# Edges, block counts, degrees, projection and the fetching of pairs prepared in one stage

## The chip, the cores and the metric

The kernel runs on one core of a Trainium2 chip. The core has TensorE for matrix products (PE in the profile; PEld is its loading of weights), VectorE (DVE), ScalarE (ACT), GpSimd (POOL) and SyncE (SP), which here only issues DMAs. POOL and ACT can issue DMAs too. The metric is the device time of one execution in microseconds (us): the median of three runs of the kernel before is 5550.05 us (5543.01 to 5557.91).

## The reference

A graph network works on 3125 nodes with 256 features and 53125 edges, sorted by target. Four layers follow one another; each normalizes the nodes, sends messages along the edges, and adds what arrives to the nodes. Only the first layer and what prepares it are touched here:

```python
def gcn(h, row, col, ew, W, ...):       # edges and self-loops
    deg  = segment_sum(ew_sl, row_sl)   # a weighted degree of the sources
    dinv = where(deg > 0, rsqrt(deg), 0)
    norm = dinv[row_sl] * ew_sl * dinv[col_sl]
    xw   = h @ W                        # projection of the nodes
    h7   = segment_sum(xw[col_sl] * norm[:, None], row_sl) + b
h = relu(layernorm(x));  x = x + mlp(gcn(h, ...))
# three more layers: a second GCN, three attention layers, an edge attention
```

## The kernel before, in words

A program is a row of *stages*. A stage (`class Stage`) has its own buffers and semaphores and holds one list of instructions for each engine, written out by hand; engines wait for one another by semaphores. All engines meet at a stage's end, after which its semaphores are cleared by POOL. The nodes stand as 25 blocks (NB) of 128 rows. The edges stand as 128 partitions of 418 (T), each edge as 8 numbers (`c.pack`: source, target, type, weight, three attributes, a one), so that one field of neighbouring edges lies 32 bytes apart.

Ahead of the first layer stand four stages.

1. `constants` makes small tables; POOL clears 3.2 MB (`c.blank`).
2. `load_edges` (L150 to L292). SP loads edges, nodes and a weight, stores the packed edges as `edge_rows`, and clears four tables of sums in memory with `c.blank` (L193 to L196). DVE packs the edges, takes the nodes' statistics (L224), and counts for 26 limits how many targets lie under the limit (L241, with an accumulated sum per partition). ACT normalizes the blocks (L255) and drains PE; PE turns each block (L278) and multiplies it by the weight (L289), and behind all blocks sums the counts over the partitions (L292).
3. `source_degrees` (L309 to L455). From the counts DVE works out where each of 232 *pairs* (256 edges that belong to one block of targets) begins (L366 to L393). SP, ACT and POOL then fetch each pair from `edge_rows` into one partition of `c.raw` (`fetch_pairs`, in lots of eight; 14 lots by SP, 8 by ACT, 7 by POOL). Beside it the degree is summed in 38 lots of 11 tiles: DVE marks the low and high part of each source (L405, L407) and multiplies 7 of the 11 tiles by the weight (L410), ACT multiplies the other 4 (L435), PE adds up the products (L450). Three buffers of marks go round: DVE waits until the lot three before it is used.
4. `load_pairs` (L458 to L570). Of the fetched pairs tables and masks are made. SP loads small weights, stores `source_rows`, four `field_rows` and last the masks (`mask_rows`, 116 partitions of 10 KB, L490), and awaits all of it at the stage's end (L492).

Then `spread_sum` (L829 and following) runs for 116 quads: SP loads a broadcast of `source_rows` for each (`L0s_wide`, L879, all eight buffers at the start), DVE compares with it (L905), PE mixes, ACT copies, POOL adds the rows to memory with one indirect DMA for each of 464 tiles (L866).

Of the kernel before, what the change touches and what calls it, by code (L numbers as in the profile page):

```python
# [5 lines left out]
I32 = mybir.dt.int32  # L6
# [142 lines left out]

def load_edges(nc, c, a):  # L150


    with Stage(nc, "edges") as st:
        ints = [st.sb(f"int{k}", [P, T], I32) for k in range(3)]
        weight, attr = st.sb("weight", [P, T]), st.sb("attr", [P, T, 3])
        junk = st.sb("junk", [P, T])
        less = st.sb("less", [P, NB + 1])
# [3 lines left out]
        mean, var, gap, shift = (st.sb(x, [P, NB]) for x in ("mean", "var", "gap", "shift"))  # L161
        total = st.ps("total", [P, NB + 1])
        flips = [st.ps(f"flips{s}", [P, 512]) for s in range(2)]
        product = [st.ps(f"product{s}", [P, 512]) for s in range(2)]
        cleared, landed, packed, counted, summed, stored = (
# [3 lines left out]
                                "turned_ready", "product_ready", "taken"))  # L169
        block = st.block()  # L170
# [4 lines left out]
        def _(sp):  # L175
            sp.wait_ge(cleared, 1)
            for to, source, w_of in ((ints[0], a["src"], 1), (ints[1], a["dst"], 1), (ints[2], a["edge_type_3"], 1),
                                     (weight, a["edge_weight"], 1), (attr, a["edge_attr_3"], 3)):
                flat = source if w_of == 1 else source.rearrange("e k -> (e k)")
                to = to[:, :] if w_of == 1 else to[:, :, :].rearrange("p t k -> p (t k)")  # L180
                rows = flat[0:whole * T * w_of].rearrange("(p t) -> p t", t=T * w_of)
                rest = flat[whole * T * w_of:E * w_of].rearrange("(p t) -> p t", p=1)
                sp.dma_start(to[0:cut, :], rows[0:cut, :]).then_inc(landed, 16)
                sp.dma_start(to[cut:whole, :], rows[cut:whole, :]).then_inc(landed, 16)
                sp.dma_start(to[whole:whole + 1, 0:(E - whole * T) * w_of], rest).then_inc(landed, 16)
            full = N // P * P
            sp.dma_start(c.x[:, 0:NB - 1, :], a["x"][0:full, :].rearrange("(b p) d -> p b d", p=P)).then_inc(x_landed, 16)
            sp.dma_start(c.x[0:N - full, NB - 1, :], a["x"][full:N, :]).then_inc(x_landed, 16)
# [8 lines left out]
            sp.wait_ge(stored, 16)  # L197

        @block.vector
        def _(dve):  # L200
# [14 lines left out]
            dve.memset(c.pack[:, :, 7], 1.0)  # L215
            dve.wait_ge(landed, 15 * 16)
# [4 lines left out]
            dve.wait_ge(packed, 1)  # L221
            dve.wait_ge(x_landed, 32)
# [23 lines left out]
        @block.scalar  # L246
        def _(act):
            def drain(t):
                act.wait_ge(flipped, t + 1)
                wait(act, product_ready, t - 2)  # L250
                act.activation(turned[t % 3][:, :, :], flips[t % 2][:, 0:2 * P].rearrange("p (k e) -> p k e", k=2), ACT.Copy
                               ).then_inc(turned_ready, 1)

            def normalized(t):
                act.activation(c.h[:, t, :], c.x[:, t, :], ACT.Relu, bias=shift[:, t:t + 1], scale=gap[:, t:t + 1]  # L255
                               ).then_inc(normed, 1)

            act.wait_ge(safe, 1)
            act.activation(gap[:, :], var[:, :], ACT.Sqrt).then_inc(rooted, 1)
            act.wait_ge(shifted, 1)  # L260
            normalized(0)
            normalized(1)
            drain(0)
            for t in range(NB):
                if t + 2 < NB:
                    normalized(t + 2)
                if t + 1 < NB:
                    drain(t + 1)
                act.wait_ge(product_ready, t + 1)
                act.activation(c.q[:, t, :], product[t % 2][:, 0:D], ACT.Copy).then_inc(taken, 1)  # L270

        @block.tensor
        def _(pe):
            def flip(t):
                pe.wait_ge(normed, t + 1)
                wait(pe, turned_ready, t - 1)
                for k in range(2):
                    last = pe.transpose(flips[t % 2][:, k * P:(k + 1) * P], c.h[:, t, k * P:(k + 1) * P], c.ident[:, :])  # L278
                last.then_inc(flipped, 1)

            pe.wait_ge(w_landed, 16)
            flip(0)
            for t in range(NB):
                if t + 1 < NB:
                    flip(t + 1)
                pe.wait_ge(turned_ready, t + 1)
                wait(pe, taken, t - 1)
                for k in range(2):
                    last = pe.matmul(product[t % 2][:, 0:D], turned[t % 3][:, k, :], w[:, k, :], start=k == 0, stop=k == 1)  # L289
                last.then_inc(product_ready, 1)  # L290
            pe.wait_ge(counted, NB + 1)
            pe.matmul(total[:, :], c.ones[:, :], less[:, :], start=True, stop=True).then_inc(summed, 1)  # L292


def fetch_pairs(nc, eng, engine, c, landed, lots):

    K = 8
    for i in range(K * lots.start, K * lots.stop, K):
        _, starts = nc.values_load_multi_w_load_instructions(
            c.start_i[0:1, i:i + K], engines=[engine], min_val=0, max_val=E,  # L300
            skip_runtime_bounds_check_because="the table of starts holds none above E")
        for k in range(K):
            j = i + k
            eng.dma_start(c.raw[j % CH:j % CH + 1, j // CH, :, :].rearrange("p e f -> p (e f)"),
                          c.edge_rows[bass.ds(starts[k], PAIR), :].rearrange("(a e) f -> a (e f)", a=1)
                          ).then_inc(landed, 16)


def source_degrees(nc, c):  # L309


    C, SHARE = 11, 4
    BY_SP, BY_ACT, BY_POOL = range(0, 14), range(14, 22), range(22, NPR // 8)
    LO = 64
    HI = NP // LO
    with Stage(nc, "degrees") as st:
        size, size_i, nothing = st.sb("size", [P, NB]), st.sb("size_i", [P, NB], I32), st.sb("nil", [P, NB])
        offset, step = st.sb("offset", [P, NB + 1]), st.sb("step", [P, NB + 1])
        turn_i, turn = st.sb("turn_i", [CH, 2], I32), st.sb("turn", [CH, 2])
        reached, stepped = st.sb("reached", [CH, 2, NB + 1]), st.sb("stepped", [CH, 2, NB + 1])  # L320
        place = st.sb("place", [CH, 2, 2])
        along = st.sb("along", [CH, 2, 2, CH])
        high_i, high, low = st.sb("high_i", [P, T], I32), st.sb("high", [P, T]), st.sb("low", [P, T])
        lows = [st.sb(f"lows{h}", [P, C, LO]) for h in range(3)]
        highs = [st.sb(f"highs{h}", [P, C, HI]) for h in range(3)]
        total = st.sb("total", [HI, 3 * LO])
        full, seen = st.sb("full", [P, NB]), st.sb("seen", [P, NB])
        sums, degree = st.ps("sums", [HI, 512]), st.ps("degree", [P, 512])
        rows = st.ps("rows", [P, 512])
        done, numbered, spread_out, tables_ready, split, marked, hot, used, tallied, joined, safe, rooted = (  # L330
            st.sem(x) for x in ("done", "numbered", "spread_out", "tables_ready", "split", "marked", "hot", "used",
                                "tallied", "joined", "safe", "rooted"))
        landed, act_landed, pool_landed, laid, scaled = (
            st.sem(x) for x in ("landed", "act_landed", "pool_landed", "laid", "scaled"))
        block = st.block()

        @block.sync
        def _(sp):
            sp.wait_ge(tables_ready, 1)
            fetch_pairs(nc, sp, mybir.EngineType.SP, c, landed, BY_SP)  # L340
            sp.wait_ge(landed, 16 * 8 * len(BY_SP))
            sp.wait_ge(act_landed, 16 * 8 * len(BY_ACT))
            sp.wait_ge(pool_landed, 16 * 8 * len(BY_POOL))
            sp.wait_ge(c.blanked, 32 * KT)
# [2752 lines left out]
```

## Time and profile before

| what | value |
|---|---|
| median of three runs | 5550.05 us |
| profiled execution: its own time | 5545.85 us |
| profiled execution: its span | 5544.2 us |
| busy in the span: PE, PEld, DVE, ACT, POOL | 4197.0, 3343.1, 3813.0, 1625.0, 3340.8 us |
| the four preparing stages | 0 to 209 us of the span |
| DMA, mean | 173 GB/s |

Busy time is what an engine's instructions took; the time that it waited stands as "idle before" with what ended it ("releaser"). The profiled execution is a single one, 1.65 us of which lie outside its span. The shares of busy time are means over stages with different limits, so the stretch that is changed is read by itself, in order of time.

### The profile page before, as it was taken

The numbers are of one execution on the slowest core, as the hardware profiler recorded it, in microseconds if no ns is written. First come the engines' busy times: TensorE is split into PE (matmuls) and PEld (weight loads), VectorE is DVE, ScalarE is ACT, GpSimd is POOL, SyncE is SP. The second block draws the span as 40 slices with busy tenths as digits, with TensorE's granted clock in tenths as the row PEclk, the third lists the DMA queues.
The fourth block names the chain that finished last, engine by engine and source line by source line (L and its number), as shares of the span: only waits on it lengthen the run. The fifth ranks groups of instructions, "written<-read, shape, count | busy, mean of one in ns | idle before, by whom it ended". The sixth has DMA issues, their size and how long they took to land. (4 is left out here: it accounts for less than half of the span.)

```text
span 5544.2 us, 68390 instructions
## 1 busy us (share of the span) xinstructions
PE 4197.0 (76%) x19108; PEld 3343.1 (60%) x19108; DVE 3813.0 (69%) x8691; ACT 1625.0 (29%) x3882; POOL 3340.8 (60%) x3108
## 2 busy tenths in 40 slices
PE   4666656367777678887987888799788888868886
PEld 4544445354444566666886666688666667756665
DVE  6644444275555569998536999853599996679998
ACT  3433333230000332222343222234322223522221
POOL 2388888717777467775136777513677760067775
PEclk9888888789999889998998999899899989989998
DMA  4488788736666477886027788612677862077775
GB/s 159 101 123 122 121 123 124 109 115 209 207 205 208 161 240 242 241 245 194 27 78 222 238 244 241 189 47 78 211 240 243 240 192 71 18 220 236 233 240 167
DMA packets 508432, 959.72 MB, mean 173 GB/s; under 512 B 85845, under 2 KB 298019, under 8 KB 507250
## 3 DMA queue, kind: packets, MB, share of 16 engines
q0 software_dynamic: 224512, 549.90, 39.5%
q1 hardware_dynamic: 283426, 404.92, 22.8%
q8 instruction: 168, 2.75, 0.2%
q14 instruction: 198, 1.62, 0.1%
q10 hardware_dynamic: 128, 0.52, 0.0%
HBM read 718.56 MB, written 236.50 MB: 172 GB/s over the span
## 5 line engine op out<-in xcount | busy, mean ns | idle before, releaser
L1458 POOL DMA_INDIRECT L2a_rows<-kv_rows,typed_index x960 | 953.6, 993 | 292.5 <-issue 292.5
L1763 PE MATMUL L2a_sums<-L2a_weighted,L2a_hot 128*128 128x264 f32 x2784 | 806.1, 437 | 199.0 <-DVE L2a_weighted L1613 175.0
L866 POOL DMA_INDIRECT sum_rows<-L0s_rows,L0s_row_of x464 | 730.7, 1575 | 153.1 <-issue 119.5
L1763 PEld LDWEIGHTS L2a_sums<-L2a_weighted,L2a_hot 128*128 128x128 f32 x2784 | 566.6, 213 | 342.8 <-DVE L2a_weighted L1613 199.0
L1752 PE MATMUL L2a_query<-x,L2a_turned 128*128 x2784 | 711.2, 406 | 60.3 <-ACT L2a_turned L1707 34.2
L1752 PEld LDWEIGHTS L2a_query<-x,L2a_turned 128*128 128x128 f32 x2784 | 572.5, 207 | 174.1 <-issue 80.3
L1284 POOL DMA_INDIRECT L1s_rows<-rows,index x464 | 460.1, 992 | 270.4 <-issue 133.5
L1458 POOL DMA_INDIRECT L3a_rows<-feature_rows,index x464 | 482.0, 1039 | 154.4 <-issue 154.1
L1001 PE MATMUL L0s_message<-features,L0s_share 128*128 x928 | 311.7, 495 | 304.4 <-ACT L0s_share L966 304.4
L1458 POOL DMA_INDIRECT hold<-kv_rows,typed_index x432 | 426.7, 988 | 178.0 <-issue 178.0
L2288 POOL TENSOR_SCALAR L2d_here<-hold,mask 128x256 f32<-128x256 f32 x200 | 183.1, 934 | 540.8 <-DVE hold L2364 392.8
L1715 ACT ACTIVATE L2a_hot<-L2a_hot 128x512 f32<-128x512 uint8 x348 | 218.8, 630 | 820.4 <-PE L2a_sums L1763 820.4
L1001 PEld LDWEIGHTS L0s_message<-features,L0s_share 128*128 128x128 f32 x928 | 216.7, 244 | 383.7 <-issue 347.3
L1517 DVE TENSOR_REDUCE L2a_score<-L2a_prods 128x32 f32<-128x1024 f32 x348 | 416.8, 1198 | 0.4
L900 DVE TENSOR_TENSOR L0s_hot<-count,early 128x512 f32<-128x512 f32 x116 | 80.7, 696 | 425.7 <-ACT L0s_hot L979 421.7
L1511 DVE TENSOR_TENSOR L2a_prods<-L2a_query,L2a_rows 128x1024 f32<-128x1024 f32 x240 | 291.6, 1215 | 111.7 <-DMA L2a_rows<-kv_rows,typed_index 99.1
L1352 PE MATMUL L1s_sums<-L1s_rows,L1s_hot 128*128 128x256 f32 x928 | 264.7, 411 | 123.0 <-issue 100.6
L1352 PEld LDWEIGHTS L1s_sums<-L1s_rows,L1s_hot 128*128 128x128 f32 x928 | 182.5, 205 | 287.5 <-issue 227.7
L1707 ACT ACTIVATE L2a_turned<-L2a_turn 128x512 f32<-128x512 uint8 x348 | 218.8, 630 | 441.8 <-PE L2a_query L1752 416.0
L1763 PE MATMUL L3a_sums<-L3a_weighted,L3a_hot 128*128 128x264 f32 x928 | 271.8, 440 | 65.6 <-DVE L3a_weighted L1613 58.1
L1542 DVE TENSOR_TENSOR acc<-acc,L2a_sums 128x264 f32 x696 | 286.1, 411 | 10.6 <-PE L2a_sums L1763 10.4
L1613 DVE TENSOR_TENSOR L2a_weighted<-L2a_rows,L2a_weighted 128x1024 f32<-128x1024 f32 x240 | 290.2, 1209 | 0.0
(421 smaller groups left out, 8285.4 us busy)
## 6 DMA issues: line engine op xcount, KB each, us to landing
code_rows<-L1s_code SPq DMA_DIRECT2D x116, 512.0 KB, 3.2
L3a_code<-code_rows SPq DMA_DIRECT2D x116, 512.0 KB, 4.2
L0s_wide<-source_rows SPq DMA_DIRECT2D x116, 256.0 KB, 4.0
L2a_turn<-turned_rows SPq DMA_DIRECT2D x87, 256.0 KB, 4.4
L2a_pens<-mask_rows SPq DMA_DIRECT2D x87, 256.0 KB
L2a_hot<-hot_rows SPq DMA_DIRECT2D x87, 256.0 KB, 3.7
kv_rows<-L2d_key_rows SPq DMA_DIRECT2D x50, 384.0 KB, 2.6
kv_rows<-L2d_value_rows SPq DMA_DIRECT2D x150, 128.0 KB, 2.4
```

The source lines that it names most:

```text
L866: pool.indirect_dma_start(c.sum_rows[u], bass.IndirectOffsetOnAxis(ap=row_of[:, 4 * n + u:4 * n + u + 1], axis=0), rows[n % ring][:, u, :] ...
L1001: last = pe.matmul(message[n % 2][:, u, :], share[n % 2][:, u, :], at(c.q, b[i])[:, 0:D], start=True, stop=True)
L1284: pool.indirect_dma_start(rows[n % ring][:, u, :], None, table, bass.IndirectOffsetOnAxis(ap=c.index[:, t:t + 1], axis=0)).then_inc(landed ...
L1352: last = pe.matmul(sums[j % held][:, 0:D], hot[n % hots_held][:, u, :], rows[n % ring][:, u, :], start=k == 0, stop=k == 1)
L1458: pool.indirect_dma_start(rows[n % ring][:, u, :], None, table, bass.IndirectOffsetOnAxis(ap=index_of[:, t:t + 1], axis=0)).then_inc(lande ...
L1511: dve.tensor_tensor(prods[q % 2][:, :, :], query[q % 2][:, :, :], other, ALU.mult).then_inc(multiplied, 1)
L1517: last = dve.tensor_reduce(own.rearrange("p k h -> p (k h)"), prods[q % 2][:, :, :].rearrange("p k (h d) -> p (k h) d", h=H), AX.X, ALU.add)
L1542: dve.tensor_tensor(at(c.acc, b), at(c.acc, b), sums[(m * WP + j) % held][:, :], ALU.add).then_inc(added, 1)
L1613: dve.tensor_tensor(weighted[:, 4 * q:4 * q + 4, :].rearrange("p k (h d) -> p k h d", h=H)[:, :, :, 0:HD], rows[quad % ring][:, :, values: ...
L1707: act.activation(turned[quad % 2][:, :, :].rearrange("p u e -> p (u e)"), turn8[n % 2][:, q * 4 * P:(q + 1) * 4 * P], ACT.Copy).then_inc(t ...
L1752: last = pe.matmul(query[q % 2][:, u, :], turned[quad % 2][:, u, :], at(c.q, b[2 * q + u // 2]), start=True, stop=True)
L1763: last = pe.matmul(sums[(m * WP + j) % held][:, :], hot[quad % 2][:, j % 2 * 2 + k, :], weighted[:, 2 * j + k, :], start=k == 0, stop=k == 1)
```

## The change

`source_degrees` is dissolved into `load_edges`: one stage holds both, and one meeting of the engines goes. Within it:

- The counts are taken by ACT, as sums of the signs of (limit - target), 26 instructions with an accumulated sum, which start when the targets are packed (the targets are packed first, and `dst_packed` tells ACT). DVE turns the sum of signs into a count when it reads it.
- DVE splits the sources into high and low parts before the nodes' statistics.
- The degree's lots and the nodes' blocks alternate: PE adds up lot g, then turns block g+1 and multiplies block g, for the first 25 lots; ACT multiplies 3 tiles of a lot by the weight in the first 27 lots and 6 in the last 11, and normalizes and drains the blocks between lots.
- The pairs are fetched by SP (18 lots of eight) and POOL (11 lots) alone.
- The masks' store gets a semaphore of its own, awaited at the end of `spread_sum` instead of `load_pairs`.

```diff
+    BY_SP, BY_POOL = range(0, 18), range(18, NPR // 8)
+    LOTS = T // C
+    share = [3 if g < NB + 2 else 6 for g in range(LOTS)]
...
             sp.wait_ge(stored, 16)
+            sp.wait_ge(tables_ready, 1)
+            fetch_pairs(nc, sp, mybir.EngineType.SP, c, sp_landed, BY_SP)
+            sp.wait_ge(sp_landed, 16 * 8 * len(BY_SP))
+            sp.wait_ge(pool_landed, 16 * 8 * len(BY_POOL))
+            sp.wait_ge(c.blanked, 32 * KT)
...
+            dve.tensor_scalar(edge[:, :], c.count[:, 0:NB + 1], -float(P), 0.5, ALU.mult, ALU.add)
...
-            for k in range(3):
-                dve.tensor_copy(c.pack[:, :, k], ints[k][:, :])
+            dve.tensor_copy(c.pack[:, :, 1], ints[1][:, :]).then_inc(dst_packed, 1)
+            dve.tensor_copy(c.pack[:, :, 0], ints[0][:, :])
+            dve.tensor_copy(c.pack[:, :, 2], ints[2][:, :])
...
-            for b in range(NB + 1):
-                if b == 4:
-                    dve.wait_ge(rooted, 1)
-                    dve.tensor_tensor(shift[:, :], mean[:, :], gap[:, :], ALU.mult).then_inc(shifted, 1)
-                if b:
-                    dve.wait_ge(counted, b)
-                dve.tensor_scalar(junk[:, :], c.pack[:, :, 1], float(P * b), 0.0, ALU.is_lt, ALU.add,
-                                  accum_out=less[:, b:b + 1]).then_inc(counted, 1)
             dve.wait_ge(summed, 1)
-            dve.tensor_copy(c.first[:, :], total[:, :])
+            then(dve.tensor_scalar(c.first[:, :], total[:, :], -0.5, 0.5 * P * T, ALU.mult, ALU.add))
...
+            act.wait_ge(dst_packed, 1)
+            for b in range(NB + 1):
+                wait(act, counted, b - 1)
+                act.activation(signs[b % 2][:, :], c.pack[:, :, 1], ACT.Sign, bias=edge[:, b:b + 1],
+                               accum_out=less[:, b:b + 1]).then_inc(counted, 1)
             act.wait_ge(safe, 1)
             act.activation(gap[:, :], var[:, :], ACT.Sqrt).then_inc(rooted, 1)
...
+            for g in range(LOTS):
                 act.wait_ge(marked, g + 1)
-                for k in range(SHARE):
+                for k in range(share[g]):
                     t = g * C + k
                     last = act.activation(highs[g % 3][:, k, :], highs[g % 3][:, k, :], ACT.Copy, scale=c.pack[:, t, 3:4])
                 last.then_inc(scaled, 1)
+                t = g - 1
+                if t == -1:
+                    drain(0)
+                if 0 <= t < NB:
+                    if t + 2 < NB:
+                        normalized(t + 2)
+                    if t + 1 < NB:
+                        drain(t + 1)
+                    take(t)
...
                 last.then_inc(used, 1)
+                if g < NB:
+                    if g + 1 < NB:
+                        flip(g + 1)
+                    project(g)
...
-                         masks[:, :, :, :].rearrange("p k x e -> p k (x e)")).then_inc(stored, 16)
-            sp.wait_ge(stored, 16 * (6 + len(copies)))
+                         masks[:, :, :, :].rearrange("p k x e -> p k (x e)")).then_inc(c.mask_stored, 16)
+            sp.wait_ge(stored, 16 * (5 + len(copies)))
```

How the change moves instructions is seen on three engines. On PE, at the start of its list (`flips` are the turned blocks, `product` the projection, `sums` the degree), the kernel before ends its blocks with the counts' total and begins the degree in another stage:

```order
L278 MATMUL edges_flips<-ident,hold 128x128 x2
L289 MATMUL edges_product<-edges_w,edges_turned 128x256 x4
L292 MATMUL edges_total<-edges_less,ones 128x26
L87 UNCONDITIONAL_BRANCH
L440 UNCONDITIONAL_BRANCH
```

and the changed kernel begins with the total and alternates:

```order
L415 MATMUL edges_total<-edges_less,ones 128x26
L417 MATMUL edges_rows<-edges_along,ones 128x464
L404 MATMUL edges_flips<-ident,hold 128x128 x2
L426 MATMUL edges_sums<-edges_lows,edges_highs 50x64 x11
L404 MATMUL edges_flips<-ident,hold 128x128 x2
L411 MATMUL edges_product<-edges_w,edges_turned 128x256 x2
L426 MATMUL edges_sums<-edges_lows,edges_highs 50x64 x11
```

The total no longer stands behind 25 blocks, and each of the first 25 lots of sums is followed by two turns and a block's product.

On ACT, in the same place of the program, the kernel before begins with the nodes:

```order
L246 UNCONDITIONAL_BRANCH
L259 ACT_TABLE_LOAD
L259 ACTIVATE edges_gap<-edges_var 128x25
L255 ACTIVATE hold<-x,edges_shift,edges_gap 128x256 x2
L251 ACTIVATE edges_turned<-edges_flips 128x256
```

and the changed kernel with the signs:

```order
L373 ACT_TABLE_LOAD
L373 ACTIVATE edges_signs,edges_less<-pack,edges_edge 128x418 x26
L376 ACT_TABLE_LOAD
L376 ACTIVATE edges_gap<-edges_var 128x25
L363 ACTIVATE hold<-x,edges_shift,edges_gap 128x256 x2
L384 ACTIVATE edges_highs<-edges_highs,pack 128x50 x3
L359 ACTIVATE edges_turned<-edges_flips 128x256
```

Twenty-six signs and a second load of function tables have come ahead of the square root, and three scalings of a lot stand before each drain.

On SP, at the end of `load_pairs` in the changed kernel (the semaphores that a row waits for are in brackets):

```order
L467 DMA field_rows<-meta_fields 116x2x256 x3
L470 DMA mask_rows<-hold 116x4x640 [waits meta_filled]
L87 UNCONDITIONAL_BRANCH [waits meta_stored]
L852 UNCONDITIONAL_BRANCH [waits barrier_Pool_Activation_PE_DVE_SP_release]
L859 DMA L0s_wide<-source_rows 128x512 x8
```

The order of SP's DMAs is that of before; only what the branch at the stage's end waits for leaves the masks out.

## Rows read from the trace of the kernel before

**Rows 1.** Stretches: length, then PE, PEld, DVE, ACT, POOL busy; PEclk; DMA share; GB/s.

```profile
68.00:80.40 12.40, 12.19 (x63) 9.56 (x62) 0.17 (x1) 10.84 (x30) 0.00 (x0) 1.00 0.00 1
...
93.00:97.00 4.00, 4.00 (x41) 4.00 (x40) 3.93 (x7) 2.04 (x8) 2.57 (x6) 0.50 0.12 31
...
200.00:205.00 5.00, 0.00 (x0) 0.00 (x0) 0.00 (x0) 0.00 (x0) 0.00 (x0) 0.50 0.25 97
```

**Rows 2.** Timeline of DVE to the pairs' tables: start, length, what, [idle before].

```profile
22.02 1.30 DVE L218 CAST pack<-edges_int 128x418 f32<-128x418 int32 x3 [9.02 <-DMA edges_attr<-edge_attr_in]
...
32.80 8.27 DVE L224 BATCH_NORM_STATS2 edges_stats<-x 128x6 f32<-128x256 f32 x25 [8.46 <-DMA x<-x_in]
...
42.68 0.32 DVE L233 RECIPROCAL edges_var<-edges_var 128x25 f32<-128x25 f32 x1
...
80.23 0.18 DVE L244 COPY first<-edges_total 128x26 f32<-128x26 f32 x1 [12.60 <-PE edges_total L292]
...
81.31 0.11 DVE L366 TENSOR_TENSOR degrees_size<-first 128x25 f32<-128x25 f32 x1
...
87.84 0.39 DVE L393 CAST block_i<-degrees_rows 128x232 int32<-128x232 f32 x1
```

**Rows 3.** Timeline of DVE: one lot of the degree, and the copy behind the last.

```profile
162.51 0.88 DVE L405 TENSOR_TENSOR degrees_lows<-count,degrees_low 128x704 f32<-128x704 f32 x1
...
164.06 0.52 DVE L410 TENSOR_TENSOR degrees_highs<-degrees_highs,pack 128x350 f32<-128x350 f32 x1
164.51 0.88 DVE L405 TENSOR_TENSOR degrees_lows<-count,degrees_low 128x704 f32<-128x704 f32 x1
...
172.67 0.21 DVE L413 COPY degrees_total<-degrees_sums 50x64 f32<-50x64 f32 x1 [2.08 <-PE degrees_sums L450]
```

**Rows 4.** Timeline of PE: two of the blocks' turns, and two merged groups of sums.

```profile
56.65 0.38 PE L278 MATMUL edges_flips<-ident,hold 128*128 128x128 f32 x2
...
77.94 0.38 PE L278 MATMUL edges_flips<-ident,hold 128*128 128x128 f32 x2
...
92.69 6.50 PE L450 MATMUL degrees_sums<-degrees_lows,degrees_highs 128*50 128x64 f32 x66 [5.51 <-ACT degrees_highs L435]
...
160.90 3.86 PE L450 MATMUL degrees_sums<-degrees_lows,degrees_highs 128*50 128x64 f32 x66 [1.99 <-ACT degrees_highs L435]
```

**Rows 5.** ACT: four groups by line and shape (busy, mean ns), and a timeline row.

```profile
L979 ACT ACTIVATE L0s_hot<-L0s_hot 128x512 uint8<-128x512 f32 x116 | 72.1, 621 | 0.0
...
L255 ACT ACTIVATE hold<-x,edges_shift,edges_gap 128x256 f32<-128x256 f32 x25 | 14.7, 591 | 3.4 <-DVE edges_shift L238 3.4
...
L570 ACT ACTIVATE features<-features,dinv 128x256 f32<-128x256 f32 x25 | 10.1, 492 | 0.0
...
L567 ACT ACTIVATE meta_fields<-raw 116x512 f32<-116x512 f32 x4 | 4.2, 1118 | 0.5 <-PEq L87 0.5
...
175.21 4.18 ACT L567 ACTIVATE meta_fields<-raw 116x512 f32<-116x512 f32 x4 [0.52 <-PEq L87]
```

**Rows 6.** Timeline of SP and POOL: the fetching of pairs.

```profile
88.57 58.33 SPq L304 DMA_DIRECT2D raw<-edge_rows  x112
...
105.19 4.49 POOL L304 DMA_DIRECT2D raw<-edge_rows  x8 [0.69 <-issue]
```

**Rows 7.** SP's wait for the masks' store, and the timeline around it.

```profile
SPq L87 <- DMA mask_rows<-hold: 13.8, 1, 13.8
...
194.61 0.24 SPq L490 DMA_DIRECT2D mask_rows<-hold  x1
...
196.27 0.17 DVE L547 TENSOR_SCALAR linked<-meta_apart 8x29 f32<-8x29 f32 x1
209.01 3.66 SPq L879 DMA_DIRECT2D L0s_wide<-source_rows  x8
...
212.18 1.11 DVE L905 TENSOR_SCALAR L0s_same<-L0s_wide,early 128x128 f32<-128x128 f32 x4 [0.89 <-DMA L0s_wide<-source_rows]
```

**Rows 8.** The page's row of POOL's scattered additions behind the preparation.

```profile
L866 POOL DMA_INDIRECT sum_rows<-L0s_rows,L0s_row_of x464 | 730.7, 1575 | 153.1 <-issue 119.5
```

More of the change, by code:

```diff
@@ L147, in _, with fetch_pairs @@
                               None, ALU.is_equal).then_inc(made, 1)
-def load_edges(nc, c, a):
+def fetch_pairs(nc, eng, engine, c, landed, lots):
+    K = 8
+    for i in range(K * lots.start, K * lots.stop, K):
+        _, starts = nc.values_load_multi_w_load_instructions(
+            c.start_i[0:1, i:i + K], engines=[engine], min_val=0, max_val=E,
+            skip_runtime_bounds_check_because="the table of starts holds none above E")
+        for k in range(K):
+            j = i + k
+            eng.dma_start(c.raw[j % CH:j % CH + 1, j // CH, :, :].rearrange("p e f -> p (e f)"),
+                          c.edge_rows[bass.ds(starts[k], PAIR), :].rearrange("(a e) f -> a (e f)", a=1)
+                          ).then_inc(landed, 16)
+def load_edges(nc, c, a):
+    C = 11
+    BY_SP, BY_POOL = range(0, 18), range(18, NPR // 8)
+    LO = 64
+    HI = NP // LO
+    LOTS = T // C
+    share = [3 if g < NB + 2 else 6 for g in range(LOTS)]
     with Stage(nc, "edges") as st:
@@ L155, in load_edges @@
         weight, attr = st.sb("weight", [P, T]), st.sb("attr", [P, T, 3])
-        junk = st.sb("junk", [P, T])
-        less = st.sb("less", [P, NB + 1])
+        signs = [st.sb(f"signs{k}", [P, T]) for k in range(2)]
+        edge, less = st.sb("edge", [P, NB + 1]), st.sb("less", [P, NB + 1])
         w = st.sb("w", [P, 2, D])
@@ L164, in load_edges @@
         product = [st.ps(f"product{s}", [P, 512]) for s in range(2)]
+        sums, degree = st.ps("sums", [HI, 512]), st.ps("degree", [P, 512])
+        rows = st.ps("rows", [P, 512])
         cleared, landed, packed, counted, summed, stored = (
@@ L243, in _ @@
-            dve.wait_ge(summed, 1)
-            dve.tensor_copy(c.first[:, :], total[:, :])
[L246 to L292, printed above, removed]
@@ L295, in fetch_pairs @@
[L295 to L306, printed above, removed]
@@ L309, in source_degrees @@
[L309 to L344, printed above, removed]
-        @block.gpsimd
-        def _(pool):
-            pool.iota(turn_i[:, :], pattern=[[CH, 2]], base=0, channel_multiplier=1).then_inc(numbered, 1)
-            pool.wait_ge(tables_ready, 1)
-            fetch_pairs(nc, pool, mybir.EngineType.Pool, c, pool_landed, BY_POOL)
-        @block.vector
-        def _(dve):
-            count = [0]
-            def then(instruction):
-                count[0] += 1
-                instruction.then_inc(done, 1)
-                dve.wait_ge(done, count[0])
-            dve.memset(nothing[:, :], 0.0)
-            dve.memset(c.before[:, 0:1], 0.0)
-            dve.memset(c.block_i[:, :], 0)
-            dve.memset(total[:, :], 0.0)
@@ L426, in _, with drain, normalized, take @@
         def _(act):
-            act.wait_ge(tables_ready, 1)
-            for g in range(T // C):
-                if g % 4 == 3 and g // 4 < len(BY_ACT):
-                    lot = BY_ACT[g // 4]
-                    fetch_pairs(nc, act, mybir.EngineType.Activation, c, act_landed, range(lot, lot + 1))
+            def drain(t):
+                act.wait_ge(flipped, t + 1)
+                wait(act, product_ready, t - 2)
+                act.activation(turned[t % 3][:, :, :], flips[t % 2][:, 0:2 * P].rearrange("p (k e) -> p k e", k=2), ACT.Copy
+                               ).then_inc(turned_ready, 1)
+            def normalized(t):
+                act.activation(c.h[:, t, :], c.x[:, t, :], ACT.Relu, bias=shift[:, t:t + 1], scale=gap[:, t:t + 1]
+                               ).then_inc(normed, 1)
+            def take(t):
+                act.wait_ge(product_ready, t + 1)
+                act.activation(c.q[:, t, :], product[t % 2][:, 0:D], ACT.Copy).then_inc(taken, 1)
+            act.wait_ge(dst_packed, 1)
[3 more added lines that the diff above has]
+                               accum_out=less[:, b:b + 1]).then_inc(counted, 1)
+            act.wait_ge(safe, 1)
+            act.activation(gap[:, :], var[:, :], ACT.Sqrt).then_inc(rooted, 1)
+            act.wait_ge(shifted, 1)
+            normalized(0)
+            normalized(1)
+            for g in range(LOTS):
                 act.wait_ge(marked, g + 1)
-                for k in range(SHARE):
+                for k in range(share[g]):
                     t = g * C + k
@@ L436, in _, with flip, project @@
                 last.then_inc(scaled, 1)
-            act.wait_ge(safe, 3)
-            act.activation(c.dinv[:, SRC, :], full[:, :], ACT.Sqrt).then_inc(rooted, 1)
+                t = g - 1
[7 more added lines that the diff above has]
+                    take(t)
+            act.wait_ge(kept, 3)
+            act.activation(c.dinv[:, SRC, :], full[:, :], ACT.Sqrt).then_inc(degree_rooted, 1)
         @block.tensor
         def _(pe):
+            def flip(t):
+                pe.wait_ge(normed, t + 1)
+                wait(pe, turned_ready, t - 1)
+                for k in range(2):
+                    last = pe.transpose(flips[t % 2][:, k * P:(k + 1) * P], c.h[:, t, k * P:(k + 1) * P], c.ident[:, :])
+                last.then_inc(flipped, 1)
+            def project(t):
+                pe.wait_ge(turned_ready, t + 1)
+                wait(pe, taken, t - 1)
+                for k in range(2):
+                    last = pe.matmul(product[t % 2][:, 0:D], turned[t % 3][:, k, :], w[:, k, :], start=k == 0, stop=k == 1)
+                last.then_inc(product_ready, 1)
+            pe.wait_ge(counted, NB + 1)
+            pe.matmul(total[:, :], c.ones[:, :], less[:, :], start=True, stop=True).then_inc(summed, 1)
             pe.wait_ge(spread_out, 1)
@@ L444, in _ @@
                       stop=True).then_inc(laid, 1)
-            for g in range(T // C):
+            pe.wait_ge(w_landed, 16)
+            flip(0)
+            for g in range(LOTS):
                 pe.wait_ge(hot, g + 1)
```

86 lines of the change are left out of this document (57 added, 29 removed).

## The prediction

> **What bounds the kernel now.** I read the stretches first, to see which engine is busy where, then the timelines of DVE, PE and ACT through the preparation, and last SP's waits. The preparation is a chain that nothing else covers: behind it POOL's 464 scattered additions of 1575 ns follow each other with 153.1 us of idle time between them, mostly issue [rows 8], so whatever the preparation ends earlier, the kernel should end earlier. In that chain three engines take turns. DVE packs and counts, then sits idle 12.60 us until PE has run through the blocks and then summed the counts [rows 2]; from 68.00 to 80.40 PE is busy 12.19 of 12.40 us while DVE has 0.17 [rows 1]. In the degree's lots DVE goes from one lot to the next in 2.00 us (162.51 to 164.51) [rows 3] while PE needs 6.50/3 = 2.17 us per lot in the stretch where its granted clock is 0.50 (1.2 GHz), and 3.86/3 = 1.29 later [rows 1, 4]. At the end SP waits 13.8 us for the masks [rows 7].
>
> **The counts.** They now start when the targets are packed: a third of the 1.30 us of the three casts, 22.02 + 0.43 = 22.5 [rows 2]. No Sign, and no sum on ACT over a field of the packed edges, is in the trace. The nearest row by its reading is the Copy of 512 values that lie 32 bytes apart: four take 4.18 us and the last one 1.118, so one starts every (4.18 - 1.118)/3 = 1.02 us [rows 5]. Of this some 0.1 is fixed; the rest in proportion to 418 of 512 values gives 0.75 + 0.1 = 0.85. A bias from memory costs about 0.1 more (591 against 492 ns for Relu and Copy of the same 256 values), and I take the reading of the accumulator as another 0.07, an estimate: 1.02 us per Sign, 26.5 for all, ending at 49.0. From below the bound is a Copy of 512 values side by side, 621 ns [rows 5]: 0.53 for 418, with the same additions and 0.1 of overlap 0.6, 15.6 us. From above 1.3 us, if nothing overlaps: 33.8. I take 1.02, since the operand is the same kind of field.
>
> The Trainium skill (ScalarE: Activation LUTs, section What ACT_TABLE_LOAD costs) has it otherwise: whatever the function, an ACTIVATE with a bias from memory takes about 280 ns + 0.833 ns per value and overlaps its neighbour by about 93 ns, by which 26 would take an estimated 13.9 us. The trace agrees with it for values side by side (591 ns for 256), not for those 32 bytes apart (1118 ns for 512). The Trainium skill's page SBUF — State Buffer (Door 1: The DMA port swizzle) names 16-byte lines whose crossing costs, which the 1118 bears out.
>
> **From the counts to the tables.** For PE's sum over the partitions and the hand-overs on both its sides I take 0.7, an estimate: 49.7. Turning signs into counts is one small operation, 0.2. Then the chain of small operations is the old one, 81.31 to 88.23, 6.9 us [rows 2]: the lots start at 56.8, the tables are ready at about 56.2. Before, the same point was 88.23, so 31.4 us come earlier, and the operations that split the sources no longer stand between it and the lots. Where they went, and the new small fills, DVE is idle anyway: 9.02 us before the casts, 8.46 before the nodes [rows 2]. The split is four operations on 418 values, each of about the 0.43 of a cast: some 2 us, which it would cost without that cover. The counts on DVE vanish, but DVE's own chain of statistics still ends at 42.68 + 0.32 = 43.0 [rows 2], a floor below which faster signs win nothing.
>
> **The lots.** DVE's multiplication covers 8 of 11 tiles instead of 7 in 27 lots, 5 in the last 11. From 0.45 us for 350 values (164.06 to 164.51) [rows 3] that is about +0.06 and -0.11: 2.06 and 1.89 per lot, in all 27 x 2.06 + 11 x 1.89 = 76.4 against 76.0. DVE alone would neither gain nor lose. But PE now has a block in each of the first 25 lots. A block takes (77.94 - 56.65)/18 = 1.18 us at a clock of 1.00 [rows 1, 4]; with 1.29 a lot is 2.47 on PE, more than 2.06, so **PE becomes the bound** there. First sums: 56.8 + 2.06 + 0.3 = 59.2. PE has been idle, and after idle stretches rows stand at 0.50 [rows 1]; two lots at that clock cost 2 x (0.88 + 0.80) = 3.4 more, with the block slowed like the sums (1.18 x 2.17/1.29 = 1.98). 25 lots: 61.8. The last block ends at 124.4, its sums 1.2 earlier; that frees DVE for lot 27 at 123.2, eleven lots of 1.89 follow, with 0.4 for PE's backlog: 144.4. DVE then waited 2.08 us for the last sums [rows 3]; two more scalings on ACT of 0.255 (2.04 us for 8 [rows 1]) make it 2.6: 147.0. From the copy behind the last lot to the next stage took 175.21 - 172.67 = 2.5 [rows 3, 5]: `load_pairs` starts at 149.5 instead of 175.2. **Gain 25.7.**
>
> What of this was on the path before: PE's 25 x 1.18 = 29.5 us of blocks ended the wait of 12.60; they now lie beside the lots; ACT's eight stretches of fetching, in which no tile was scaled, go. What comes: SP fetches 18 x 8 = 144 pairs at 58.33/112 = 0.52 us, 75.0; POOL 88 pairs at (4.49 + 0.69)/8 = 0.65, 57.0 [rows 6]. From 56.2 they end at 131.2 and 113.2, before 147.0. The clearing of the sums' tables is in SP's queue ahead of them and keeps the DMA engines busy until 68 (0.00 behind it [rows 1]); even if SP issued nothing until then, it would end at 143 and cost nothing, though the cover is thin. The second table load stands on ACT behind the signs, while DVE reads the root only at the end of its chain of small operations.
>
> **The masks.** The wait of 13.8 us goes, but what is late next? The masks' 116 x 10 = 1160 KB still move: from 200 to 205 the DMA share is 0.25 at 97 GB/s [rows 1], four engines' worth of sixteen. They end where they did, 14.0 us after their issue. The eight broadcasts of `spread_sum` stand behind them on SP's queue, and DVE cannot compare before the first has landed: it waited 0.89 us for it, until 212.18, 3.17 after issue [rows 7]. A broadcast is 256 KB over sixteen engines, 16 KB on each; at 97/4 GB/s per engine its share behind the masks is 0.7 us. In the old clock: 194.61 + 0.24 + 13.8 = 208.65, and 0.9 more: 209.6 instead of 212.18. **Gain 2.6**, not 13.8. The bounds are 0 (broadcasts and masks share, and both are later) and 12.2 (rival 2).
>
> That second half is where a rule speaks against the change. The Trainium skill (DMA: Bandwidth & Descriptors, sections Queues, rings and completion order, and Why a DMA increments its semaphore by 16 and not by 1) says that a copy is spread over the largest number up to 16 that divides its slowest dimension, and that each DMA engine takes a queue's descriptors in ring order. By it 116 partitions give four engines, and a later DMA of SP waits on those. The trace agrees with the four (0.25); the order no row here shows.
>
> **Sum.** 25.7 + 2.6 = 28.3. The profiled execution took 5545.85 us; less 28.3 is 5517.6. It stands 4.2 below the median of the runs, from which it would be 5521.8. I forecast **5520**, between them. The main uncertain terms are the Sign (26 x 0.1 = 2.6 us for each tenth) and PE's lot (25 x 0.1 = 2.5), together some 10 us to each side.
>
> **Rivals.**
>
> 1. *PE stays at half clock.* For it: rows at 0.50 stand where lots restart [rows 1], and the merged loop starts after a long idle stretch. Then a lot is 2.17 + 1.98 = 4.15: 25 x 1.68 = 42.0 more, less the 3.4 counted, and 13 x 0.28 = 3.6 in the last lots, where PE would be the bound: 42.2 - 28.3 = 13.9 slower than the median before, 5564. Against it: with blocks alone PE was busy 12.19 of 12.40 us at 1.00 [rows 1], and lots with blocks leave it less idle than lots alone. It decides from a mean lot of 3.6 us up, where 25 x 1.1 eats the 28.3.
> 2. *The masks hold nothing up*, if the broadcasts pass them. The stage then ends at 196.44 + 0.36, and the first broadcast is used 3.17 later, at 200.0: 12.2 instead of 2.6, 9.6 more, 5510. For it: SP's wait is the only thing seen between 196.44 and 209.01 [rows 7]. Against: one queue, and sixteen engines include the four.
> 3. *The signs run as for values side by side*, 0.6 us each, ending at 38.1. Then DVE's 43.0 is the bound and the lots start 6.7 earlier at most: 5513. The Trainium skill's page on ScalarE says so; the field's row of 1118 ns says no.
> 4. *ACT and PE hand over in turn.* ACT's list is strict: scalings, normalizing, drain, taking. If the taking of a block holds up the next lot's scalings and these PE, a lot is 2.47 + 0.7, as four hand-overs of under 0.2. 25 x 0.7 = 17.5 lost: a gain of 10.8, 5538. For it: ACT's work on a lot is up to 3 x 0.255 and three operations of up to 0.591 [rows 5], 2.5 us, as long as PE's. Against it: drain and taking are of the shorter kind, and the taking falls into PE's next sums.
>
> **How the numbers follow.** My forecast has 0.56; rival 1 0.05, rival 2 0.11, rival 3 0.15, rival 4 0.13. About 0.3% (17 us) is what a measurement of this kernel tells from no change. The forecast and rivals 2 and 3 are faster by more: 0.82. Rival 4 is within it: 0.13. Rival 1 is slower: 0.05. The range 5500 to 5540 reaches up to rival 4 and down to rivals 2 and 3 together (5503).
>
> **What would show it.** In the changed profile: signs starting every 1.02 us from 22.5 and ending near 49; the tables' copy near 56; PE nearly without idle time in the first 25 lots at 2.5 us each and clock 1.00, DVE then waiting for PE's sums; the raw fetches of SP ending near 131; `load_pairs` starting near 150; the masks' store still 14 us long with DVE waiting some 9 us for the first `L0s_wide`, and POOL's additions beginning 28 us earlier. The forecast is wrong if a lot is over 3 us, if `load_pairs` waits for fetched pairs, or if the time won at the first addition is given back in `spread_sum`.

## The result and the profile after

The changed kernel takes 5525.81 us (median of 6 runs, 5519.71 to 5533.81) against 5553.01 (6 runs, 5543.01 to 5557.91) for the kernel before beside it: ratio 0.9957 [0.9946, 0.9968], 27.2 us faster. Its profiled execution took 5525.71 us, with a span of 5524.1.

ACT's timeline (start, length, what, [idle before]): the first two Signs, and the last.

```profile
23.38 1.05 ACT L373 ACTIVATE edges_signs<-pack,edges_edge 128x418 f32<-128x418 f32 x1 [13.33 <-DVE pack L271]
24.33 0.19 ACT L373 ACTIVATION_READ_ACCUMULATOR edges_signs<-pack,edges_edge 128x1 f32 x1
24.43 1.04 ACT L373 ACTIVATE edges_signs<-pack,edges_edge 128x418 f32<-128x418 f32 x1
...
49.11 1.02 ACT L373 ACTIVATE edges_signs<-pack,edges_edge 128x418 f32<-128x418 f32 x1
```

A Sign starts every (49.11 - 23.38)/25 = 1.03 us; the reading of the accumulator (0.19) lies half over the end of its Sign and half over the start of the next, so a Sign starts as the one before it ends. DVE's timeline now, for [rows 2, 3]:

```profile
50.95 0.19 DVE L299 TENSOR_SCALAR first<-edges_total 128x26 f32<-128x26 f32 x1 [6.76 <-PE edges_total L415]
...
57.15 0.40 DVE L326 CAST start_i<-edges_rows 128x232 int32<-128x232 f32 x1 [1.91 <-PE edges_rows L417]
...
58.08 0.88 DVE L333 TENSOR_TENSOR edges_lows<-count,edges_low 128x704 f32<-128x704 f32 x1
...
150.37 0.22 DVE L342 COPY edges_both<-edges_sums 50x64 f32<-50x64 f32 x1 [2.63 <-PE edges_sums L426]
```

The counts reach DVE at 50.95 instead of 80.23, and the copy behind the last lot stands at 150.37 instead of 172.67: 22.3 us earlier. PE's timeline shows the first lot and a later one (sums, flip and product of a block):

```profile
60.57 2.56 PE L426 MATMUL edges_sums<-edges_lows,edges_highs 128*50 128x64 f32 x22 [3.03 <-ACT edges_highs L384]
63.06 0.69 PE L404 MATMUL edges_flips<-ident,hold 128*128 128x128 f32 x2
63.54 1.61 PE L411 MATMUL edges_product<-edges_w,edges_turned 128*128 128x256 f32 x4
65.09 1.43 PE L426 MATMUL edges_sums<-edges_lows,edges_highs 128*50 128x64 f32 x22
66.45 0.44 PE L404 MATMUL edges_flips<-ident,hold 128*128 128x128 f32 x2
66.72 1.03 PE L411 MATMUL edges_product<-edges_w,edges_turned 128*128 128x256 f32 x4
67.68 1.43 PE L426 MATMUL edges_sums<-edges_lows,edges_highs 128*50 128x64 f32 x22
```

From 65.09 on a lot takes 67.68 - 65.09 = 2.59 us. The stretch (columns as in [rows 1]) and DVE's waits (us, times, longest) say who waits for whom:

```profile
75.00:95.00 20.00, 20.00 (x221) 16.37 (x220) 16.22 (x24) 14.88 (x48) 14.90 (x32) 1.00 0.14 35
```

```profile
DVE edges_lows L333 <- PE edges_sums L426: 11.0, 25, 0.5
```

PE is busy 20.00 of 20.00 us and DVE 16.22; DVE waits 25 times for PE's sums, 0.44 us on the mean. The masks' store, timelines of SP, DVE and POOL:

```profile
172.29 0.24 SPq L470 DMA_DIRECT2D mask_rows<-hold  x1
174.38 11.32 SPq L859 DMA_DIRECT2D L0s_wide<-source_rows  x8
...
188.47 1.11 DVE L886 TENSOR_SCALAR L0s_same<-L0s_wide,early 128x128 f32<-128x128 f32 x4 [11.80 <-DMA L0s_wide<-source_rows]
...
198.46 1.71 POOL L846 DMA_INDIRECT sum_rows<-L0s_rows,L0s_row_of  x1 [23.05 <-DVE L0s_row_of L907]
...
1065.22 1.54 POOL L846 DMA_INDIRECT sum_rows<-L0s_rows,L0s_row_of  x1 [0.30 <-issue]
```

SP's wait of 13.8 us [rows 7] has become DVE's wait of 11.80 for the first broadcast, and the eight broadcasts take 11.32 us to issue instead of 3.66. The first and last additions of the kernel before:

```profile
221.97 1.69 POOL L866 DMA_INDIRECT sum_rows<-L0s_rows,L0s_row_of  x1 [11.93 <-DVE L0s_row_of L926]
...
1092.30 1.54 POOL L866 DMA_INDIRECT sum_rows<-L0s_rows,L0s_row_of  x1 [0.30 <-issue]
```

The first addition is 23.5 us earlier, the last 27.1. The 464 additions between took 870.3 and 866.8 us; their code is the same, so those 3.6 are no work of the change that I can name. Behind the last addition the changed kernel took 7.0 us longer (4458.9 us to the end of the span against 4451.9), so that its span is only 20.1 us shorter, 5524.1 against 5544.2. That code too is the same: over the twelve profiles of this document it took 4448.3 to 4465.7 us.

### The profile page after: what moved, and what is told of

Its sections match the earlier page's. It is cut to its first block and busy times, and to the rows that moved or that the text cites. A ratio compares the mean times of both kernels' runs of the same rounds, so it can differ in the third digit from the quotient of the medians.

```text
span 5524.1 us, 68368 instructions
## 1 busy us (share of the span) xinstructions
PE 4197.9 (76%) x19108; PEld 3337.0 (60%) x19108; DVE 3789.7 (69%) x8640; ACT 1654.0 (30%) x3930; POOL 3357.5 (61%) x3140
```

## The experiments

My theory: the gain is the counts' leaving of DVE, less what PE's longer lots and the masks' store give back. Medians of one kernel differ from one set of runs to the next by nearly as much as the effects sought (the changed one gave 5525.81 and 5520.85), so each verdict rests on a place in the trace: DVE's copy behind the lots, its first compare, POOL's first and last addition. All medians stand in the table at the end.

**The two halves apart.** e1 is the changed kernel with the old wait back, e2 the kernel before with the new one:

```
 e1, load_pairs:   sp.wait_ge(stored, 16 * (5 + len(copies)))
                 + sp.wait_ge(c.mask_stored, 16)
 e2, load_pairs: - sp.wait_ge(stored, 16 * (6 + len(copies)))
                 + sp.wait_ge(stored, 16 * (5 + len(copies)))
     spread_sum: + sp.wait_ge(c.mask_stored, 16)      (at its end)
```

> The changed kernel with the masks' store awaited in load_pairs again: the merged preparation alone. If the first broadcast of the next stage waits behind the masks' store anyway (my theory), the stage ends near 186.3 us, the broadcasts are issued in 3.7 us instead of 11.3, the first is used near 190, and the kernel is 1.4 to 2.6 us slower than the changed one, about 5528. If the later wait was worth what it took (13.8 us), it is 12 us slower, about 5538.

> The kernel before with the masks' store awaited in spread_sum: that part alone. Theory: the idle time moves from SP's wait to DVE's wait for the first broadcast, about 11 us, and the kernel gains 1.4 to 2.6 us, about 5551. Rival: it gains 12, about 5541.

e1, timelines of SP and DVE:

```profile
172.84 0.24 SPq L470 DMA_DIRECT2D mask_rows<-hold  x1
187.32 3.66 SPq L860 DMA_DIRECT2D L0s_wide<-source_rows  x8
...
190.89 1.11 DVE L887 TENSOR_SCALAR L0s_same<-L0s_wide,early 128x128 f32<-128x128 f32 x4 [1.29 <-DMA L0s_wide<-source_rows]
```

e2, the same:

```profile
194.44 0.24 SPq L490 DMA_DIRECT2D mask_rows<-hold  x1
...
210.73 1.11 DVE L906 TENSOR_SCALAR L0s_same<-L0s_wide,early 128x128 f32<-128x128 f32 x4 [11.91 <-DMA L0s_wide<-source_rows]
```

From the masks' issue to the first compare e1 takes 18.05 us and the changed kernel 16.18: the later wait is worth 1.9 there, and 1.4 at the first addition (27.57 against 26.17 after the issue). e2 agrees from the other side: 17.57 before, 16.29 in e2, 1.3; 0.7 at the first addition. So up to the first addition the second half of the change gives 1 to 2 us, not 12, and the first half the rest. Behind it nothing shows these 1 to 2 us: e1's last addition (1064.27) even stands 1.0 before the changed kernel's, and e2's interval holds a ratio of 1.

**Where the masks' store stands.** e3 issues it in `spread_sum` behind the first eight broadcasts, e4 from ACT behind its scaling of the features, f4 as two copies:

```
 e3, spread_sum:   for n in range(wides): load_wide(n)
                 + sp.dma_start(mask_rows, hold)
 e4, load_pairs, ACT: + act.wait_ge(filled, 1); act.dma_start(mask_rows, masks)
 f4, load_pairs:   for own in (slice(0, 112), slice(112, CH)):
                       sp.dma_start(mask_rows[own], masks[own])
```

> The changed kernel with the masks' store issued in spread_sum, behind its first eight broadcasts. Theory (the broadcasts wait because the store stands ahead of them): the first broadcast is used about 3.2 us after its issue, near 177.6 instead of 188.5, and the kernel gains 10 to 11 us, about 5515. Rival: the store then holds up later transfers of the stage (the storing of one-hots, the next broadcasts) and the gain is below 3.

> The changed kernel with the masks' store issued by ACT, so in another queue than the broadcasts, at the same moment and with the same packets. If the order within SP's queue holds the broadcasts up, the first is used near 178 and the kernel gains about 10, 5516. If it is the four DMA engines whatever the queue, the first is used near 188 and the time stays at 5526; if the four serve both queues in turn, it lies between, 3 to 7 earlier.

> The changed kernel with the masks' store in the same place, as one copy of 112 partitions and one of 4. Theory (116 partitions are spread over four DMA engines, 112 over sixteen): the store is through in about 4 us instead of 14, the first broadcast is used near 179 instead of 188.5, no later store waits, and the last addition ends 9 to 10 us earlier. Rival: the time of the store is that of its bytes or packets, not of the engines; then it stays at 14 us and nothing changes.

DVE's first compare in e3, and later waits of ACT and POOL in it:

```profile
177.40 1.11 DVE L886 TENSOR_SCALAR L0s_same<-L0s_wide,early 128x128 f32<-128x128 f32 x4 [1.08 <-DMA L0s_wide<-source_rows]
...
199.73 0.38 ACT L952 ACTIVATE L0s_turn<-L0s_mixed 128x256 uint8<-128x256 f32 x1 [10.88 <-DMA turned_rows<-L0s_turn]
...
201.78 1.57 POOL L844 DMA_INDIRECT sum_rows<-L0s_rows,L0s_row_of  x1 [7.00 <-ACT L0s_rows L941]
```

e4, SP's issuing of the broadcasts and DVE's first compare:

```profile
173.50 12.19 SPq L859 DMA_DIRECT2D L0s_wide<-source_rows  x8
...
181.14 1.11 DVE L886 TENSOR_SCALAR L0s_same<-L0s_wide,early 128x128 f32<-128x128 f32 x4 [5.36 <-DMA L0s_wide<-source_rows]
```

f4, the stretch around the store (columns as in [rows 1]), its first compare and its last addition:

```profile
172.00:176.00 4.00, 0.00 (x0) 0.00 (x0) 3.66 (x9) 0.00 (x0) 0.77 (x2) 0.50 0.86 272
```

```profile
179.48 1.12 DVE L887 TENSOR_SCALAR L0s_same<-L0s_wide,early 128x128 f32<-128x128 f32 x4 [3.29 <-DMA L0s_wide<-source_rows]
...
1057.08 1.54 POOL L847 DMA_INDIRECT sum_rows<-L0s_rows,L0s_row_of  x1 [0.30 <-issue]
```

In e3 the first compare comes 11.1 us sooner, as the theory has it, and its rival is right about what follows: ACT waits 10.88 us for the storing of `turned_rows` and POOL 7.00 for ACT, so of 11.0 us at the first addition (187.50) 7.6 are left at the last (1057.62). That it is the masks that hold this storing up is argued from the order of the queue. In e4 the queue is another, and DVE still waits 5.36: its compare comes 7.3 us sooner (0.9 of it its copy behind the lots already had), where about 10 was expected if the order in SP's queue alone held the broadcasts up and nothing if the four engines did so from any queue. The 6.4 that remain fit the case between, four engines that serve both queues in turn (3 to 7). The eight broadcasts took 12.19 us to issue even here, so the order within one queue can't be what slows their issuing. f4 takes the cause away. The DMA share is 0.86 at 272 GB/s where one copy had 0.25 at 97 [rows 1] (from 172.5 to 174.0, almost all of it ahead of the broadcasts, it is 0.91 at 283); DVE waits 3.29 instead of 11.80 (expected near 179, 179.48 measured), POOL has no such wait as in e3, and the last addition ends 8.1 us sooner than in the changed kernel, 0.5 of which its copy behind the lots already had.

The Trainium skill (DMA: Bandwidth & Descriptors, section Why a DMA increments its semaphore by 16 and not by 1) gives a copy the largest number up to 16 that divides its slowest dimension: four engines for 116 partitions, sixteen for 112. These shares agree with it. By its section Queues, rings and completion order each DMA engine takes a queue's descriptors in ring order, with which 11.80 in the same queue against 5.36 in another agrees.

**The Signs.** f1 lets them read a copy of the targets that lies side by side; f2 counts on DVE again:

```
 f1: + dve.tensor_copy(dst, ints[1]).then_inc(dst_packed, 1)
     - act.activation(signs[b % 2], c.pack[:, :, 1], ACT.Sign, bias=edge[b], accum_out=less[b])
     + act.activation(signs[b % 2], dst,             ACT.Sign, bias=edge[b], accum_out=less[b])
 f2: - act.activation(... ACT.Sign ...)
     + dve.tensor_scalar(signs[0], c.pack[:, :, 1], float(P * b), 0.0, ALU.is_lt, ALU.add, accum_out=less[b])
```

> The changed kernel with the Signs reading a copy of the targets whose values lie side by side, not 32 bytes apart. Theory (the price of a Sign is that of the field it reads): one starts every 0.6 us instead of 1.03, the last ends near 38.5 us instead of 49.1, and then DVE's own statistics (reciprocal near 43 to 44) are last; the lots start near 51 instead of 58.1 and the kernel gains 6.5 to 7.5 us. Rival: a Sign with a sum costs 1.03 whatever lies where, and nothing changes.

> The changed kernel with the counts on DVE again, as comparisons of 0.95 us behind its statistics: the merged stage without the Signs. Theory: the counts end near 68.5, the lots start near 76 instead of 58.1, load_pairs starts 18 us later than in the changed kernel (near 171 instead of 152.9), and about 18 of the gain of 27 go, to about 5544. Rival (most of the gain is the blocks beside the lots, not the Signs): it loses less than 10.

f1, timelines of ACT and DVE:

```profile
38.26 0.63 ACT L374 ACTIVATE edges_signs<-edges_dst,edges_edge 128x418 f32<-128x418 f32 x1
...
43.34 0.32 DVE L297 RECIPROCAL edges_var<-edges_var 128x25 f32<-128x25 f32 x1
43.57 0.12 DVE L300 TENSOR_SCALAR first<-edges_total 128x26 f32<-128x26 f32 x1
...
50.64 0.88 DVE L334 TENSOR_TENSOR edges_lows<-count,edges_low 128x704 f32<-128x704 f32 x1
...
142.62 0.22 DVE L343 COPY edges_both<-edges_sums 50x64 f32<-50x64 f32 x1 [2.63 <-PE edges_sums L427]
```

A Sign takes 0.63 us instead of 1.03, and now DVE's own statistics are last: the counts are read straight behind the reciprocal, with no wait. The lots start 7.4 us sooner and the copy stands 7.75 sooner. The Trainium skill (ScalarE: Activation LUTs, section What ACT_TABLE_LOAD costs) has about 280 ns + 0.833 ns per value for an ACTIVATE with a bias from memory, by which 418 values take an estimated 0.63 us: this run agrees with it for values side by side, the changed kernel's 1.03 does not for values 32 bytes apart. For 256 values it gives an estimated 0.49 us, which agrees with the 492 ns of the row with one operand from memory [rows 5]; the 591 ns that the prediction sets beside it are those of a row that reads two, scale and bias.

f2, DVE's timeline:

```profile
66.12 0.90 DVE L301 TENSOR_SCALAR_CACHE_REDUCE edges_signs<-pack 128x418 f32<-128x418 f32 x1
...
67.75 0.19 DVE L304 COPY first<-edges_total 128x26 f32<-128x26 f32 x1 [0.72 <-PE edges_total L415]
...
167.75 0.22 DVE L347 COPY edges_both<-edges_sums 50x64 f32<-50x64 f32 x1 [2.63 <-PE edges_sums L426]
```

Without the Signs the copy stands at 167.75: 17.4 of the 22.3 us are theirs, and 4.9 are left to the rest of the first half, which no run takes apart. Two parts of it can be read: DVE has the counts 12.5 us sooner than before (67.75 for 80.23) though it counts itself, since PE's total no longer stands behind the blocks (its wait for that total is 0.72 instead of 12.60), and from there to the copy it takes 7.6 us longer (100.00 for 92.44), since PE has the blocks in the lots now. The run times lose more than the trace: ratio 1.0004 [0.9995, 1.0013], some 8 us above what 5.6 us won at the first addition (216.33) would give. The profiled execution is the shortest of the eleven (5537.93 us, the others up to 5556.11), so its trace need not show where the others lose, and that stays open.

**The lots.** f3 puts the 25 blocks into two of three lots over all 38:

```
 - share = [3 if g < NB + 2 else 6 for g in range(LOTS)]
 + share = [3 for g in range(LOTS)]
 + block_of = {g: (2 * g + 1) // 3 for g in range(LOTS) if g % 3 < 2 and (2 * g + 1) // 3 < NB}
```

> The changed kernel with the blocks in two of three lots over all 38, instead of one in each of the first 25, and three tiles scaled on ACT in every lot. Theory (PE is the bound of a lot with a block, at 1.36 for the sums and 1.235 for a block): PE is busy nearly without a pause, 38 x 1.36 + 25 x 1.235 + 2 for cold starts = 84.6 us from the first sums, and load_pairs starts about 5 us earlier, near 148. Rival (ACT and PE wait for each other in turn): PE shows pauses and nothing is gained. DVE's own floor, 38 x 2.06, would allow 11 us.

Two lots' sums with no block between them, the next flip, a stretch, and the copy:

```profile
67.97 2.71 PE L427 MATMUL edges_sums<-edges_lows,edges_highs 128*50 128x64 f32 x44
70.61 0.44 PE L405 MATMUL edges_flips<-ident,hold 128*128 128x128 f32 x2
```

```profile
75.00:95.00 20.00, 20.00 (x248) 17.25 (x247) 19.00 (x29) 14.24 (x49) 14.74 (x31) 1.00 0.14 34
```

```profile
144.34 0.22 DVE L343 COPY edges_both<-edges_sums 50x64 f32<-50x64 f32 x1 [3.92 <-PE edges_sums L427]
```

PE stays at 20.00 of 20.00 while DVE rises from 16.22 to 19.00, and the copy comes 6.0 us sooner: in the changed kernel PE had too much in the first 25 lots and too little in the last 13. The first addition is 5.8 sooner (192.67), the last is not (1066.89): in this execution the additions took 874.2 us.

**Together.** g1 has the edits of f1, f3 and f4; the changed kernel ran once more beside it.

> The changed kernel with three of the edits together: targets side by side, blocks in two of three lots, masks' store over sixteen DMA engines. If they add up, load_pairs starts near 152.9 - 7.8 - 5.7 = 139.4 us, the first broadcast is used 27 us later, the first addition starts near 198.5 - 22 = 176.5, and the kernel is about 20 us faster than the changed one, near 5505. If SP's fetching of pairs (its end was 132 to 135 us) becomes the bound, load_pairs starts later than 139.4 by as much as that ends later.

> The changed kernel itself once more beside the other, to see how far two profiles of one kernel differ behind the preparation: load_pairs should start within 1 us of 152.9 and the first addition within 1 us of 198.5; the 464 additions and all that follows may differ by 5 us or more, since the code there is the same in all these kernels and its length has scattered by as much.

g1, DVE's copy, its first compare, and POOL's first and last addition:

```profile
135.95 0.22 DVE L344 COPY edges_both<-edges_sums 50x64 f32<-50x64 f32 x1 [3.93 <-PE edges_sums L428]
...
165.75 1.11 DVE L890 TENSOR_SCALAR L0s_same<-L0s_wide,early 128x128 f32<-128x128 f32 x4 [3.51 <-DMA L0s_wide<-source_rows]
...
176.50 1.78 POOL L850 DMA_INDIRECT sum_rows<-L0s_rows,L0s_row_of  x1 [15.50 <-ACT L0s_rows L945]
...
1045.01 1.55 POOL L850 DMA_INDIRECT sum_rows<-L0s_rows,L0s_row_of  x1 [0.30 <-issue]
```

They add up: the first addition stands at 176.50, as forecast, and SP's fetching, done at 99.80 + 30.08 = 129.9, is not the bound. In the repeat of the changed kernel it stood at 197.53 and the last at 1064.19, within 1.1 us of the first profile, while the span was 5.8 longer (5529.9).

| kernel | median us (runs) | ratio to before [95%] |
|---|---|---|
| e1 old wait back | 5520.77 (6) | 0.9955 [0.9940, 0.9971] |
| e2 before, new wait | 5543.51 (12) | 0.9994 [0.9983, 1.0005] |
| e3 masks behind | 5516.35 (6) | 0.9948 [0.9932, 0.9963] |
| e4 masks by ACT | 5510.09 (6) | 0.9939 [0.9924, 0.9954] |
| f1 targets apart | 5517.83 (5) | 0.9940 [0.9927, 0.9953] |
| f2 counts on DVE | 5550.65 (11) | 1.0004 [0.9995, 1.0013] |
| f3 blocks spread | 5521.08 (5) | 0.9950 [0.9937, 0.9963] |
| f4 masks on sixteen | 5515.72 (6) | 0.9940 [0.9928, 0.9952] |
| g1 all three | 5499.65 (5) | 0.9914 [0.9900, 0.9927] |
| changed, again | 5520.85 (5) | 0.9952 [0.9938, 0.9965] |

g1 beats both kernels: 21 us below the changed one in the same set, the intervals apart. Of the single edits to the changed kernel only f2's has an interval apart from the changed one's (0.9957 [0.9946, 0.9968]): what e3, e4, f1, f3 and f4 win is shown at places in the trace and not by the medians. The medians that were expected for e1 (5528), e2 (5551), e4 (5516 at the lowest), f2 (5544) and g1 (5505) were missed by 5 to 8 us.

## Why the prediction was right, and where its sizes were off

- *The counts.* 1.02 us a Sign was forecast and 1.03 came; f1 shows that the reason was the right one, the field's spacing. The parts of the 1.02 (0.1 fixed, 0.1 for the bias, 0.07 for the accumulator) were not measured one by one, so that their sum fits to 0.01 is partly luck. The Signs started 0.9 later (23.38 for 22.5), since the edges landed later and a cast alone took 0.55.
- *To the tables.* From the counts to the lots it took 7.1 us, as forecast. The lots started at 58.08 instead of 56.8.
- *PE as the bound.* This was right, but 2.47 us a lot was too little: the sums take 66.45 - 65.09 = 1.36 behind a block, not 1.29, and the block 67.68 - 66.45 = 1.23, not 1.18. I had both from stretches in which each ran alone. f3 has the sums both ways: two lots in 70.61 - 67.97 = 2.64, so 1.28 for the lot that follows sums. 25 x 0.12 = 3.0 us: the mis-sized term.
- *Two lots at half clock, 3.4 us.* Only the first was slow, (65.09 - 60.57) - 2.59 = 1.9 us, and the granted clock stands at 1.00 in these rows:

```profile
60.00:63.00 3.00, 2.43 (x22) 2.38 (x22) 2.96 (x6) 1.98 (x7) 2.82 (x6) 1.00 1.03 441
```

  So the granted clock doesn't tell why. Nor does the DMA traffic: in f2 the first lot's sums, from 77.39 on, take the same 2.56 us at a granted clock of 1.00, with a DMA share of 0.17 from 78 to 80 us where it is 1.03 here. The cause stays open.
- *The copy.* 147.0 forecast, 150.37 measured: 1.3 from the start, 3.0 from the lots, -1.5 from the cold start, some 0.6 at the end. The gain of the first half is 22.3, not 25.7.
- *The fetching.* SP issued its 144 pairs in 75.90 us (75.0 forecast), ending at 59.13 + 75.90 = 135.0, before the copy: hidden, as said.
- *The masks.* The mechanism was right (the broadcasts wait behind four engines; 11.80 where "some 9" was forecast). The price was 1 to 2 us in place of 2.6: the first compare came 16.18 us after the masks' issue, where 209.6 - 194.61 = 15.0 was forecast. From 179 to 184 the DMA share is 0.70, not the masks' 0.25, so broadcasts and store ran side by side; that this is the whole of the 1.2 us isn't shown.
- *The sum.* The first addition came 23.5 us earlier instead of 28.3; the interval of the medians' 27.2 (18 to 30) holds both. Nothing of it was given back in `spread_sum`, where the last addition came 27.1 earlier, but the span is only 20.1 shorter. What follows the first addition scatters by more than the 4.8 us that the sum was off, so that the time came within 6 us of 5520 owes some luck to it.
- *The rivals.* Rival 1 fell: only the first lot was as slow as its 4.15 us (65.09 - 60.57 = 4.52), and from there on a lot took 2.59. Rival 2 fell by DVE's wait of 11.80, and by e1 and e2. Rival 3 fell for this kernel and is right for f1's. Rival 4 fell, since PE shows no pause from 75 to 95 us.

## What to carry to other kernels

A wait that is moved later frees little (1 to 2 of 13.8 us here) while the transfer keeps its place in the queue and its few DMA engines: look at the engines' share while it runs, and at who issues next. When two stages become one loop, add up each engine's work per turn, with durations from a stretch where the operations alternate, and spread the one that is over the others' turn. A field that is read many times over is worth a copy that lies side by side (here 26 Signs of 1.03 us became 0.63).

## What the runs showed of the hardware that I had not expected

- Issuing can be slowed by a transfer that is under way: the eight broadcasts took 3.66 us to issue alone, 11.32 behind the masks' store in the same queue and 12.19 beside it when it was in ACT's queue (e4).
- The spacing of the values costs ACT 0.40 us of 1.03 for 418 values (0.63 side by side).
- Sums that follow sums are 0.08 us a lot cheaper on PE than sums that follow a block (1.28 and 1.36).
- The first lot's sums on PE took 2.56 us against 1.43 later, while the granted clock stood at 1.00 (in all ten profiles of the merged stage).
